# Decay rows by a second scan, alpha rows by DMA, both batches of a pair solved in one call, six rings

## The diff under test

- `decay_row` comes from a second scan on VectorE over `alpha0`, with the first alpha of each chunk as the added term (`alpha_start`), not from a matmul with `first_row` (`a_D`) and four scaled copies on ScalarE.
- Slots 0 and 1 still make the row of alphas by a matmul that spreads it over all partitions. For slots 2 to 7 alpha is a column of the k, v, beta matmul (its weight is copied by GpSimd into `wkvb`); its 4 values per partition are written to DRAM (`alpha_out`), read back to all partitions (`alpha_in`), and GpSimd splits off each chunk's first value (`alpha_cut`). Only slots 0 and 1 call `a_alpha`.
- The solve pieces take both slots of a pair in one call (8 chunks in one bank). The 64-wide transposes `i_Z64` are gone: `i_X32` computes the transposed corner by one more 32x32 matmul per chunk, and ScalarE puts `Z64` together (`i_Zd`).
- `NB` is 6. The first loads are in another order: the zeroing of the images and the `w_down` loads stand behind `x_load(2)` and `x_load(3)`.
- All five sequences are new.

The diff, cut to its core:

```diff
-    NI = 9
+    NI = 8
     QUADS = P // Q
-    NB = 5
+    NB = 6
     PAIRS = 4
+    ROWS_ON_PE = 2
...
-        alpha_first = [sb(f"alpha_first{p}", [P, NC, 1]) for p in range(2)]
-        first_row = sb("first_row", [P, P])
+        alpha_start = [sb(f"alpha_start{p}", [P, NC, P]) for p in range(2)]
...
-            sp.dma_start(xin[0][:, :, :], x[0].rearrange("(c p) d -> p c d", p=P)).then_inc(x_loaded[0], 16)
-            sp.dma_start(wkvb[:, 0:KV0], ins["w_kvb"]).then_inc(S.wkvb_loaded, 16)
-            sp.dma_start(xin[1][:, :, :], x[1].rearrange("(c p) d -> p c d", p=P)).then_inc(x_loaded[1], 16)
-            for dst, src in router:
-                sp.dma_start(dst, src).then_inc(S.early_router, 16)
-            for image in t_image:
-                sp.dma_start(image, consts["zeros"]).then_inc(S.image_zeroed, 16)
-            for dst, src in late:
-                sp.dma_start(dst, src).then_inc(S.late_loaded, 16)
-
-            for k in range(KH):
-                sp.dma_start(w_down[:, k, :, :], ins["w_down_T"][k * P:(k + 1) * P]).then_inc(S.down_loaded, 16)
-            sp.wait_ge(S.image_zeroed, 32)
+            def first_loads():
+
+                for p in range(2):
+                    sp.dma_start(xin[p][:, :, :], x[p].rearrange("(c p) d -> p c d", p=P)).then_inc(x_loaded[p], 16)
+                sp.dma_start(wkvb[:, 0:KV0], ins["w_kvb"]).then_inc(S.wkvb_loaded, 16)
+                sp.dma_start(kvb_bias[:, :], ins["b_kvb"].partition_broadcast(P)).then_inc(S.bias_loaded, 16)
+                sp.dma_start(wqg[:, :, :], ins["w_qg"]).then_inc(S.wqg_loaded, 16)
+
+            def router_loads():
+
+                for dst, src in router:
+                    sp.dma_start(dst, src).then_inc(S.early_router, 16)
+
+            def zero_images():
+
+                for image in t_image:
+                    sp.dma_start(image, consts["zeros"]).then_inc(S.image_zeroed, 16)
+
+            def late_loads():
+
+                for dst, src in late:
+                    sp.dma_start(dst, src).then_inc(S.late_loaded, 16)
+
+            def down_loads():
+
+                for k in range(KH):
+                    sp.dma_start(w_down[:, k, :, :], ins["w_down_T"][k * P:(k + 1) * P]).then_inc(S.down_loaded, 16)
+
+            def alpha_out(n):
+
+                sp.wait_ge(S.beta_ready, n + 1)
+                sp.dma_start(alpha_image[n].rearrange("(c p) -> p c", p=P), beta[n % 2][:, :, 1], allow_slow_non_contiguous=True).then_inc(alpha_sent[n], 16)
+
+            def alpha_in(n):
+
+                sp.wait_ge(alpha_sent[n], 16)
+                sp.wait_ge(S.gamT_ready, n - 1)
+                sp.wait_ge(S.decay_ready, n - 1)
+                sp.dma_start(alpha0[n % 2][:, :], alpha_image[n].partition_broadcast(P)).then_inc(alpha_landed[n], 16)
...
+                if u == 0:
+                    sp.wait_ge(S.image_zeroed, 32)
...
-            x_load(2); x_load(4); x_load(3); x_load(5); l_out(0); l_in(0); x_load(6); t_out(0); t_in(0)
-            l_out(1); l_in(1); x_load(7); t_out(1); t_in(1); l_out(2); x_own(); l_in(2); t_out(2); t_in(2)
-            l_out(3); l_in(3); t_out(3); t_in(3); row_out(0); row_out(2); row_out(1); row_out(3); y_out(0)
-            y_out(1); y_out(2); y_out(3); y_end()
+            first_loads(); late_loads(); router_loads(); x_load(2); x_load(3); down_loads(); x_load(4); l_out(0)
+            zero_images(); l_in(0); alpha_out(2); x_load(5); x_load(6); alpha_out(3); alpha_in(2); t_out(0)
+            t_in(0); alpha_in(3); l_out(1); l_in(1); alpha_out(4); alpha_in(4); t_out(1); t_in(1); x_load(7)
+            alpha_out(5); alpha_in(5); l_out(2); l_in(2); alpha_out(6); alpha_in(6); t_out(2); t_in(2); x_own()
+            alpha_out(7); alpha_in(7); l_out(3); l_in(3); t_out(3); t_in(3); row_out(0); row_out(2); row_out(1)
+            row_out(3); y_out(0); y_out(1); y_out(2); y_out(3); y_end()
...
+            def wa_column():
+
+                pool.wait_ge(S.wkvb_loaded, 16)
+                pool.wait_ge(S.bias_loaded, 16)
+                pool.wait_ge(S.cols_loaded, 16)
+                pool.tensor_copy(wkvb[:, 2 * P + 1:KV0], wa_col).then_inc(S.wa_col_ready, 1)
+                pool.tensor_copy(kvb_bias[:, 2 * P + 1:KV0], ba_col).then_inc(S.wa_col_ready, 1)
+
+            def alpha_cut(n):
+
+
+                pool.wait_ge(alpha_landed[n], 16)
+                wait(pool, S.decay_ready, n - 1)
+                done = 2 * (n - ROWS_ON_PE)
+                firsts = alpha0[n % 2][:, :].rearrange("p (c t) -> p c t", c=NC)[:, :, 0:1]
+                pool.tensor_copy(alpha_start[n % 2][:, :, 0:1], firsts).then_inc(S.alpha_split, 1)
+                pool.wait_ge(S.alpha_split, done + 1)
+                pool.memset(firsts, 0.0).then_inc(S.alpha_split, 1)
...
+            def i_X32(u):
+
+                act.wait_ge(S.I_ps, NI * u + 6)
 ...
+                    act.activation(Xf[u % 2][rows, :, rows_2], in_bank(u, rows), ACT.Copy, scale=-1.0).then_inc(S.X32_ready, 1)
+                wait(act, S.I_ps, NI * (u - 1) + 7)
+                act.activation(Z64[Q:H, :, 0:Q], in_bank(u, slice(Q, H)), ACT.Copy, scale=-1.0).then_inc(S.Z64_ready, 1)
+
+            def i_Zd(u):
+
+                if u == 0:
+                    act.wait_ge(S.zeroed, 3)
+                act.wait_ge(S.Zc_ready, u + 1)
+                wait(act, S.I_ps, NI * (u - 1) + 7)
+                for g in range(2):
+                    rows = slice(g * Q, g * Q + Q)
+                    act.activation(Z64[rows, :, rows], Zc[rows, :, :], ACT.Copy).then_inc(S.Z64_ready, 1)
...
-            def a_decay(b):
-
-                n, u, m, r = b
-                act.wait_ge(S.D_ps, n + 1)
-                act.wait_ge(S.alpha_ready, 2 * (n + 1))
-                wait(act, S.qa_ready, 2 * (n - 1))
-                wait(act, S.ka_ready, n - 1)
-                for c in range(NC):
-                    act.activation(decay_row[m][:, c * P:(c + 1) * P], banks(n)[0][:, c * P:(c + 1) * P], ACT.Copy,
-                                   scale=alpha_first[m][:, c, :]).then_inc(S.decay_ready, 1)
...
+            def a_decay(b):
+
+                n, u, m, r = b
+                if n < ROWS_ON_PE:
+                    dve.wait_ge(S.alpha_ready, 2 * (n + 1))
+                else:
+                    dve.wait_ge(S.alpha_split, 2 * (n - ROWS_ON_PE + 1))
+                wait(dve, S.qa_ready, 2 * (n - 1))
+                wait(dve, S.ka_ready, n - 1)
+                dve.tensor_tensor_scan(decay_row[m][:, :], alpha0[m][:, :], flat(alpha_start[m]), 0.0,
+                                       ALU.mult, ALU.add).then_inc(S.decay_ready, 1)
...
+            def i_Y(u, k):
+
+                dve.wait_ge(S.I_ps, NI * u + 2 + k)
                 if k == 0:
-                    wait(dve, S.I_ps[m], NI * (u - 1) + 6)
-                    wait(dve, S.Xd_ready[m], QUADS * u)
-                    wait(dve, S.Zc_ready[m], u)
+                    wait(dve, S.I_ps, NI * (u - 1) + 6)
+                    wait(dve, S.Xd_ready, QUADS * u)
+                    wait(dve, S.Zc_ready, u)
                     dve.wait_ge(S.X8_ready, u + 1)
-                dve.tensor_tensor(Xc[:, chunks(m), :], X8c[:, chunks(m), :], psI[m][:, 0:NC * Q].rearrange("p (c t) -> p c t", c=NC),
-                                  ALU.subtract).then_inc(S.Y_ready[m], 1)
-
-            def i_Zc(u, m):
-
-                dve.wait_ge(S.Y_ready[m], 3 * (u + 1))
-                wait(dve, S.I_ps[m], NI * (u - 1) + 5)
-                turn(Zc[:, chunks(m), :], Xc[:, chunks(m), :], S.Zc_ready[m])
+                dve.tensor_tensor(Xc[:, :, :], X8c[:, :, :], psI[u % 2][:, 0:NC2 * Q].rearrange("p (c t) -> p c t", c=NC2),
+                                  ALU.subtract).then_inc(S.Y_ready, 1)
...
                 if c == 0:
-                    pe.wait_ge(S.alpha_ready, 2 * (n + 1))
+                    if n < ROWS_ON_PE:
+                        pe.wait_ge(S.alpha_ready, 2 * (n + 1))
+                    else:
+                        pe.wait_ge(S.xnT_ready, n + 1)
                     if n == 0:
-                        pe.wait_ge(S.wkvb_loaded, 16)
+                        pe.wait_ge(S.wa_col_ready, 2)
...
-            def a_D(b):
-
-                n, u, m, r = b
-                if n == 0:
-                    pe.wait_ge(S.first_ready, 2)
-                pe.wait_ge(S.gamT_ready, n + 1)
-                pe.wait_ge(S.g_ready, n + 1)
-                mm(banks(n)[0][:, :], first_row[:, :], gamT[r]).then_inc(S.D_ps, 1)
...
+            def i_X32(u):
+
+                pe.wait_ge(S.T32_ready, u + 1)
+                for c in range(NC2):
+                    for left, right, g, g_out in ((T32, Xc, 1, 0), (Xc, T32, 1, 1), (T32, Xc, 3, 2)):
+                        rows, rows_o = slice(g * Q, g * Q + Q), slice(g_out * Q, g_out * Q + Q)
+                        last = mm(psI[u % 2][rows_o, c * Q:(c + 1) * Q], left[rows, c, :], right[rows, c, :])
+                last.then_inc(S.I_ps, 1)
...
```

(103 more changed lines are left out.)

363 lines of the change are left out of this document (135 added, 228 removed).

## The computation

```python
q, k, v = x @ Wq + bq, normalize(x @ Wk + bk), x @ Wv + bv      # x is layer-normed
alpha, beta, gate = sigmoid(x @ Wa + ba), sigmoid(x @ Wb + bb), sigmoid(x @ Wg + bg)
def step(S, ins):
    q_t, k_t, v_t, a_t, b_t, g_t = ins
    kkT = k_t[:, :, None] * k_t[:, None, :]
    trans = a_t[:, :, None] * (I - b_t[:, :, None] * kkT)
    S = einsum('bij,bjk->bik', S, trans) + b_t[:, :, None] * (v_t[:, :, None] * k_t[:, None, :])
    return (S, einsum('bc,bcd->bd', q_t, S) * g_t)
x = x + scan(step) @ Wo + bo
# then, on layer-normed x: top-2 routing over 8 experts with a capacity over all tokens,
# y = sum over e of combine[:, e] * (silu(x @ w_gate.T) @ w_down[e].T), and x + y
```

## The kernel as it stood

| | |
|---|---|
| time, median of 3 runs | 233.37 us (226.09 to 234.16) |
| the profiled execution | 227.0 us; span of its slowest core 225.2 us |
| spans of the eight cores | 215.9 to 225.2 us |
| busy on the slowest core | PE 190.2, DVE 130.9, ACT 110.7, POOL 82.5 us |
| the chain that ended last | PE 55%, DMA 14%, DVE 12%, issue 10% of the span |
| small DMAs, issue to landing (median) | `l_image<-U` 1.7 us, `block<-l_image` 2.4 us, `t_image<-block_inv` 1.6 us |
| DMA packets | 26062, of them 18704 under 512 B |

### Its profile

How to read it: one execution, slowest core, us unless ns; L and a number is a source line. 1 busy time by engine, 2 the same in 40 slices (tenths; PEclk the granted TensorE clock), 3 DMA queues, 4 the chain that set the end, 5 groups by cost and what they waited for, 6 DMA issues and landing times.

```text
span 225.2 us, 6080 instructions; the slowest of 8 cores (215.9 to 225.2 us)
## 1 busy us (share of the span) xinstructions
PE 190.2 (84%) x2281; PEld 143.9 (64%) x2281; DVE 130.9 (58%) x503; ACT 110.7 (49%) x349; POOL 82.5 (37%) x117
## 2 busy tenths in 40 slices
PE   7344898798789999899997999994999999999600
PEld 3122655456555878788785775894788889898500
DVE  4202586689356165675469455789595425964633
ACT  2264669585563676567663756531342752341200
POOL 3250209940980079900390460088006000002450
PEclk9958599999955599999999999997699999999975
DMA  4881111222130200000310100110200000202541
GB/s 111 186 225 39 48 48 32 44 51 29 26 60 1 28 1 6 3 0 3 59 21 6 29 3 0 26 6 3 26 7 3 3 3 1 93 3 71 193 108 51
DMA packets 26062, 9.33 MB, mean 41 GB/s; under 512 B 18704, under 2 KB 25104, under 8 KB 26000
## 3 DMA queue, kind: packets, MB, share of 16 engines
q1 hardware_dynamic: 25200, 8.08, 15.0%
q0 software_dynamic: 256, 0.52, 1.1%
q10 hardware_dynamic: 576, 0.34, 0.8%
HBM read 5.91 MB, written 3.28 MB: 41 GB/s over the span
## 4 chain that ended last, share of the span: by engine, by line
PE 55%; DMA 14%; DVE 12%; issue 10%; SPq 3%; POOL 2%; ACT 1%; POOLq 1%; DVEq 0%; ACTq 0%
PE psB L1153 22%; PE psI L1153 12%; PE psA L1153 9%; PE psK L1153 8%; DMA xin<-in_x_slots 6%; DVE product L828 4%; DMA t_image<-in_zeros 2%; POOL store L481 2%; DMA block<-l_image 2%; DVE store L774 1%; PE psI L1283 1%; DVE block_inv L831 1%; PE psK L1227 1%; DMA rows_image<-own_space 1%; SPq L277 1%
## 5 line engine op out<-in xcount | busy, mean ns | idle before, releaser
L481 POOL DMA_INDIRECT store<-rows_image,row_index x8 | 7.8, 977 | 37.6 <-issue 31.2
L876 DVE SCALAR_TENSOR_TENSOR pT<-psB,beta_k,store 128x128 f32<-128x128 f32 x32 | 11.1, 347 | 13.2 <-PE psB L1153 13.0
L521 ACT ACTIVATE w_end<-psB,gam_end 128x128 f32<-128x128 f32 x24 | 8.8, 367 | 19.9 <-PE psB L1153 19.8
L363 POOL TENSOR_TENSOR a_rstd<-a_veps,neg_half 128x4 f32<-128x4 f32 x8 | 8.1, 1011 | 26.0 <-DVE a_veps L761 25.9
L754 DVE BATCH_NORM_STATS2 a_st<-xin 128x6 f32<-128x128 f32 x32 | 6.9, 280 | 17.0 <-DMA xin<-in_x_slots 17.0
L582 ACT ACTIVATE xn<-xin,a_nmr,a_rstd 128x128 f32<-128x128 f32 x32 | 13.1, 481 | 6.5 <-POOL a_nmr L366 6.5
L614 ACT ACTIVATE store<-store 128x128 f32<-128x128 f32 x32 | 9.7, 303 | 10.8 <-DVE store L774 10.7
L422 POOL COPY decay_end<-decay_row 128x4 f32<-128x4 f32 x8 | 1.5, 186 | 34.4 <-ACT decay_row L652 22.9
L1153 PE MATMUL psB<-store,wT 128*128 128x128 f32 x64 | 13.6, 301 | 0.0
L899 DVE TENSOR_TENSOR og<-psB,store 128x128 f32<-128x128 f32 x28 | 8.0, 287 | 9.7 <-PE psB L1153 9.5
L547 ACT ACTIVATE Xf<-Xc 32x128 f32<-32x128 f32 x32 | 9.8, 305 | 7.5 <-DVE Xc L857 7.0
(11 more groups left out here) (244 smaller groups left out, 561.7 us busy)
## 6 DMA issues: line engine op xcount, KB each, us to landing
xin<-in_x_slots SPq DMA_DIRECT2D x9, 256.0 KB, 4.0
rows_image<-own_space SPq DMA_DIRECT2D x4, 512.0 KB, 2.9
own_space<-in_w_down_T SPq DMA_DIRECT2D x2, 512.0 KB, 8.7
l_image<-U SPq DMA_DIRECT2D x16, 32.0 KB, 1.7
Z8c<-t_image SPq DMA_DIRECT2D x4, 128.0 KB, 2.6
t_image<-in_zeros SPq DMA_DIRECT2D x2, 128.0 KB, 4.9
block<-l_image SPq DMA_DIRECT2D x16, 8.0 KB, 2.4
t_image<-block_inv SPq DMA_DIRECT2D x16, 8.0 KB, 1.6
```

The costliest lines, as they stand in the source:

```text
L363: pool.tensor_tensor(a_rstd[m][:, :], a_veps[m][:, :], neg_half[:, :], ALU.pow).then_inc(S.a_rstd_ready, 1)
L481: pool.indirect_dma_start(picked[:, k, c, :], None, rows[c], bass.IndirectOffsetOnAxis(row_index[:, k, c:c + 1], 0)).then_inc(S.picked_rea ...
L521: act.activation(w_end[m][:, :], psB0[m][:, P:2 * P], ACT.Copy, scale=gam_end[:, r, c:c + 1]).then_inc(S.w_ready[m], 1)
L876: dve.scalar_tensor_tensor(pT[m][:, :], psB0[m][:, 3 * P:4 * P], beta_k[:, r, c:c + 1], ch(gamT[r], c), ALU.mult, ALU.mult).then_inc(S.p_r ...
```

## Timing with the edit

The changed kernel took 314.49 us (312.57 to 316.26, 4 runs) against 230.09 us before (226.09 to 234.16, 4 runs). It is 39% slower, where 216 from 227.0 us would have been 5% faster.

The account below looks back on a forecast made before the run. The prediction took TensorE to bound the middle of the kernel and a load the start; 7 us and 4 us gained, 11 us off 227.0, gave 216 us, between 207 and 227.

Parts of the forecast that it names:

- 7 us off TensorE's work: Mid-kernel, where TensorE is nearly full: some 10 of 18.8 us of removed work lie there, 7 counted as gain.
- 4 us off the first loads: At the start: the third slot's load, arriving at 21.3 us, should land some 5 us sooner; 4 counted as gain.
- The sign: Whole kernel: faster, 216 us from 227.0; chance 0.78 for faster by over 2%, 0.09 for slower.
- The size of a trip: Alpha rows through DRAM: 1.6 to 2.4 us per small transfer, some 24 us for six round trips if none hides.
- the strongest way to the other side: Alpha's DMA trips ahead of solve transfers: 18 us exposed against 11 gained, 234 us; chance of slower 0.09.
- SyncE's sequence held by the trips: On SyncE: two DMA trips per alpha row stand in its one sequence ahead of solve transfers; 18 us exposed.
- TensorE's terms: `first_row`, six slots' alpha matmuls and 64-wide transposes go, extra 32x32 matmuls return about 2 us: 18.8 us less, 7 counted.
- VectorE has room for the scans: Mid-kernel stretches, VectorE busy 15 to 16 of 25 us: it can take eight scans, 9.7 us, less some merged calls.
- The first load: At the start: with zeroing and `w_down` behind it, the third slot's load lands some 5 us sooner; 4 counted.

## Afterwards

### Why the prediction was wrong: four-byte writes to DRAM, and a full VectorE sequence

The prediction was 216 us, from 227: 7 us off TensorE's work and 4 us off the first loads. The change took 314.5 us, 88 us more than the 226.5 of the kernel before. The sign was wrong.

**The main cause** is the write of each alpha row to DRAM as 512 pieces of 4 bytes. It takes 19.4 us from issue to landing (median of six), for 2 KB, and while such writes are open other transfers are slow as well: the solve's stores `t_image<-block_inv` land in 5.9 us, 1.6 before. With the same write in 128 pieces of 16 bytes, and the same transfers, waits and sequences, it lands in 2.5 us and the kernel takes 236.9 us; that is 77.6 of the 88 us. The Trainium skill, "DMA: Bandwidth & Descriptors", "Rules for kernel authors", says that a strided or non-contiguous last dim becomes one descriptor per element and advises to make it contiguous. The trace agrees: the slowest core has 29229 DMA packets with the six writes and 26061 without them, 528 a write. The measured price here is 16.9 us a write (19.4 less 2.5).

**The size of a trip was the step that failed.** The prediction's sum had no term for these trips. It named them as the strongest way to the other side, and priced them at the 1.6 to 2.4 us of the solve's small transfers, with 234 us as the outcome. A write cost eight to twelve times that. The transfers that it took that price from have pieces of 32 bytes and more: 8 KB of `t_image` land in 1.6 us. The write of alpha moves a quarter of those bytes in twice the pieces and takes 12 times as long. The diff showed the piece: a column of single floats, passed with a flag that allows a slow non-contiguous transfer. Bytes were compared where pieces should have been.

**The way it acts was only half foreseen.** The prediction had SyncE's sequence held by the trips. With all alphas used made by the matmul, and the six writes merely left in, with no read and no wait of SyncE on them, the kernel took 295.6 us, against 241.0 us without the writes; with the writes issued from ScalarE's queue, 283.9 us. So most of the loss comes from the open writes themselves, on whichever queue. The Trainium skill, "DMA: Bandwidth & Descriptors", "Rules for kernel authors", says that spreading DMAs over SP, ACT and GpSimd doesn't help their bandwidth, as all run on the same 16 DMA engines, and that it saves only time at issue. The trace agrees: the time fell by only 11.7 us, and four issues of SyncE by 13.4 us (15.16 to 1.80). How a write holds the others is open. With the writes alone in the kernel, the DMA engines were counted as fully busy behind the first two, for 7 to 38 GB/s; in the changed kernel they were idle behind the third (share 0.00 to 0.09) while the core waited. Nor do the runs tell whether the other transfers were late themselves or only reported late.

**TensorE's terms.** That TensorE loses 18.8 us of work, and that 7 of them come off the time, was the next step. The first half is near: the groups that went took 21.2 us (`first_row` 9.4, alphas 8.1, 64-wide transposes 3.7), and the extra 32x32 matmuls (`psI<-T,Xc`) add 4.1 us at the changed kernel's clock, 3.5 in the kernel without trips, where 2 were counted. The second half failed. TensorE was busy 188.1 us, only 2.1 less than before, at a granted clock of 0.74 on the slowest core, not 0.90. Even where the trips are cheap, with the pieces of 16 bytes, it is busy 182.9 us and idle 52.2 us (of 235.1), against 35.0 us idle before: 7.3 us off the work, 17.2 us onto the waits.

**That VectorE has room for the scans failed.** It was read from 15 to 16 us of work in 25 us. The second scan put alone into the kernel before made it 4.1% slower (235.7 against 226.2 us): TensorE gained 2.9 us of busy time and lost 11.3 us to waits. An engine that is idle 40% of the time between calls of a fixed sequence need not have room where it matters: in that run the chain passes over a scan on VectorE, and the next one stands ahead of the solve's `Xc`.

**The first load came as forecast; that it shortens the kernel by 4 us is not shown.** The third slot's load was to land some 5 us sooner and landed at 14.8 us, not 21.3. With all rows of alphas made by the matmul and no trips, TensorE works 18.6 us in the first 25 us, against 13.6 before, and loses this in the next 50: 31.1 us of work, against 44.8 (some 4 us of that are the `first_row` matmuls, which it no longer has to do).

**The rest.** That kernel, without trips, took 241.0 us, 14.4 over the one before. The scan alone costs 9.5 us in the old sequences; if it costs the same in the new ones, which was not run, the other 5 lie among the solve calls that take both slots, the new sequences, and a fault of that kernel itself, in which ScalarE waits 14.9 us in all for `decay_row` before it may write the next alphas. These weren't told apart.

### What to carry to other kernels

Price a DMA by its pieces before its bytes: find the contiguous run on both sides, and take the price from a transfer with the same run, not one of the same kilobytes. Before work goes from a full engine to a half-idle one, ask what stands behind the new call in the receiver's sequence, and try that one move alone: here it cost 4% by itself. A transfer on the critical path can be late behind one that isn't, on another queue (43 us over six writes here), so count what is open beside it.

### What the runs showed of the hardware that was not expected

- 2 KB to DRAM took 19.4 us in 512 pieces of 4 bytes (medians of 9.6 to 23.3 us in the other kernels with these writes) and 2.5 us in 128 pieces of 16 bytes, and 8 KB in 256 pieces of 32 bytes took 1.6 us. No run tells apart where between 4 and 16 bytes, or between 512 and 128 pieces, the price falls.
- While one 4-byte write was open, the core's DMA engines were idle (share 0.00 from 93 us to 99 us and from 101 to 109 us); behind two others, with the writes alone put into the kernel without trips, they were counted busy all of the time from 50 to 58 us for 7 to 38 GB/s.
- With the writes on ScalarE's queue, transfers of SyncE's queue that usually land in about 2 us took 11.9 and 12.8 us, the first of them for 8.9 us before this core had any such write open.
- SyncE's four issues of `t_image<-block_inv` took 12.30 us behind two such writes and a read on its queue, 15.16 us behind two writes and no read, and 1.80 us without them or with them on ScalarE's queue: the queue holds back the issuing engine too.
